# Two graph and expert layers: router logits from eight more matmul columns, routing one step earlier, and batch 7 sent in turns with the tiles given back

**Trace summary.** One profiled execution on the slowest core, in us unless ns is written; L12 is line 12 of the kernel. 1 busy time (PEld: TensorE's weight loads), 2 busy tenths in 40 slices (PEclk: granted clock), 3 DMA queues, 4 the chain that ended last, 5 costly groups with the idle time before them and its releaser, 6 DMA issues.

```text
span 919.1 us, 18083 instructions
## 1 busy us (share of the span) xinstructions
PE 738.6 (80%) x5122; PEld 547.9 (60%) x5122; DVE 717.1 (78%) x2274; ACT 454.1 (49%) x1031; POOL 575.9 (63%) x544
## 2 busy tenths in 40 slices
PE   3999999973767788948779999984498999999940
PEld 2556665542545667736345555544397999999830
DVE  5478888887857777977477888676797999999983
ACT  5345555323435454645426555543265666666620
POOL 0003777777777777777200677777787788878871
PEclk9999999975879999988799999995599999999985
DMA  9676887351135777752678897724114454536636
GB/s 353 242 303 225 294 296 278 130 162 53 47 111 142 198 206 239 214 150 84 262 268 309 312 339 292 256 76 142 45 42 135 129 159 135 153 91 194 205 119 259
DMA packets 97901, 175.74 MB, mean 191 GB/s; under 512 B 14288, under 2 KB 60368, under 8 KB 97808
## 3 DMA queue, kind: packets, MB, share of 16 engines
q1 hardware_dynamic: 79376, 134.71, 44.2%
q0 software_dynamic: 17280, 35.69, 11.2%
q10 hardware_dynamic: 1152, 4.19, 1.1%
HBM read 122.30 MB, written 52.23 MB: 190 GB/s over the span
## 4 chain that ended last, share of the span: by engine, by line
POOL 36%; PE 28%; issue 13%; DVE 11%; DMA 6%; ACT 5%; SPq 0%; POOLq 0%; ACTq 0%; DVEq 0%
POOL yq L1330 25%; PE bank L676 15%; POOL zq L1319 11%; ACT z L459 3%; PE bank L660 3%; PE bank L716 2%; PE bank L645 2%; DMA yin<-yq 2%; DMA yq<-adj,zrb 1%; PE bank L706 1%; ACT n L459 1%; PE bank L739 1%; DVE xin L981 1%; DMA zrb<-zq 1%; PE bank L830 1%
## 5 line engine op out<-in xcount | busy, mean ns | idle before, releaser
L1319 POOL DMA_INDIRECT zq<-zrow,idx x256 | 262.2, 1024 | 238.0 <-DVE tid L1115 160.5
L676 PE MATMUL bank<-adj,h 128*128 128x512 f32 x512 | 242.3, 610 | 1.1 <-DVE h L1013 1.1
L594 ACT ACTIVATE adj<-bank,b1tab 128x256 f32<-128x256 f32 x426 | 170.9, 473 | 130.1 <-PE bank L821 127.4
L821 PE MATMUL bank<-adj,w1mem 128*128 128x256 f16 x1278 | 170.5, 281 | 23.4 <-DVE adj L1258 23.4
L1330 POOL DMA_INDIRECT yq<-adj,zrb x144 | 159.1, 1105 | 43.9 <-issue 43.0
L1330 POOL DMA_INDIRECT yq<-dif,zrb x140 | 154.4, 1103 | 42.7 <-issue 41.2
L830 PE MATMUL bank<-adj,w2mem 128*128 128x256 f16 x1278 | 165.7, 276 | 0.3 <-DVE adj L1267 0.2
L821 PEld LDWEIGHTS bank<-adj,w1mem 128*128 x1278 | 121.7, 101 | 38.5 <-issue 24.1
L676 PEld LDWEIGHTS bank<-adj,h 128*128 128x128 f32 x512 | 92.8, 195 | 86.2 <-issue 77.8
L1267 DVE TENSOR_TENSOR adj<-adj 128x512 f16<-128x512 f32 (+1 forms) x142 | 136.9, 964 | 4.9
L830 PEld LDWEIGHTS bank<-adj,w2mem 128*128 x1278 | 126.0, 99 | 15.4 <-issue 0.7
(11 more groups left out here) (191 smaller groups left out, 895.1 us busy)
## 6 DMA issues: line engine op xcount, KB each, us to landing
adj<-in_adj_dram SPq DMA_DIRECT2D x60, 1024.0 KB, 10.1
zrb<-zq SPq DMA_DIRECT2D x142, 130.0 KB, 2.4
yin<-yq SPq DMA_DIRECT2D x18, 512.0 KB, 4.9
xs<-x SPq DMA_DIRECT2D x16, 512.0 KB, 7.2
xin<-xs SPq DMA_DIRECT2D x10, 512.0 KB, 5.7
adj<-yq SPq DMA_DIRECT2D x10, 512.0 KB, 4.9
xin<-in_x_dram SPq DMA_DIRECT2D x8, 512.0 KB, 5.2
zq<-zrow,idx POOLq DMA_INDIRECT x256, 3.3
```

What stands on the lines that cost most here:

```text
L594: ins = act.activation(stage[l].h32[k][:, 256 * c:256 * c + 256], hid_ps[k][c // 2][:, 256 * (c % 2):256 * (c % 2) + 256], ACT.Gelu, bias= ...
L676: ins = pe.matmul(acc[hf][:, :], h[j][:, t, 0:D], adjs[(b + l) % 2][:, t, 512 * hf:512 * hf + 512], start=(t == 0), stop=(t == T - 1))
L821: ins = pe.matmul(o, w1q[l][:, ds(e, 1), w, c * P:c * P + P], zTe[k][:, 256 * v:256 * v + 256], start=(n == 0), stop=(n == 2))
L1319: pool.indirect_dma_start(out=zq[l], out_offset=bass.IndirectOffsetOnAxis(ap=idx[b % 2][:, t, k:k + 1], axis=0), in_=zrow[b % 2][:, t, k, ...
```

**Old kernel.**

| | us |
|---|---|
| median of 3 runs | 921.25 (919.53 to 924.95) |
| the profiled execution | 920.91 |
| its span in the trace | 919.1 |
| TensorE busy | 738.6 (80%) |
| VectorE busy | 717.1 (78%) |
| GpSimd busy | 575.9 (63%) |
| ScalarE busy | 454.1 (49%) |
| GpSimd's 256 sends (L1319) | 262.2 busy, 1024 ns each |
| GpSimd's give-backs (L1330) | 159.1 and 154.4 busy, 1105 and 1103 ns each |
| sends idle before, until VectorE's `tid` (L1115) | 160.5 |

**Reference program.**

```python
def _L0_gnn_ref(x, adj, W_w, W_b, A, gate_w, gate_b):
    h = jnp.einsum('bnf,of->bno', x, W_w) + W_b
    ...
    h_prime = jax.nn.leaky_relu(jnp.einsum('bij,bjf->bif', adj, h), negative_slope=0.2)
    g = jnp.einsum('bnf,of->bno', jnp.concatenate([x, h_prime], axis=-1), gate_w) + gate_b
    coeff = jax.nn.sigmoid(g)
    return coeff * x + (1.0 - coeff) * h_prime

def _L0_ffn_ref(x, gamma, beta, Wr, br, W1, b1, W2, b2):
    xn = (x - mu) * jax.lax.rsqrt(var + EPS) * gamma + beta
    logits = jnp.einsum('bsd,de->bse', xn, Wr) + br
    top_vals, top_idx = jax.lax.top_k(logits, K)
    w = jax.nn.softmax(top_vals, axis=-1)
    ...
    # sum over the two experts of a token: w * (gelu(xn @ W1[e] + b1[e]) @ W2[e] + b2[e])

def _L1_gnn_ref(seq, adj, W, b, alpha):
    h = jnp.einsum('bni,oi->bno', seq, W) + b
    h = jnp.einsum('bnm,bmo->bno', adj, h)
    return jnp.where(h > 0, h, alpha * h)

# _L1_ffn_ref: logits = x @ Wr + br (of x before its norm), top 2, experts on
# the normed x with a scale and shift of their own per expert

x = x + _L0_gnn_ref(_layernorm(x, axis=-1), adj, ...)
x = x + _L0_ffn_ref(_layernorm(x, axis=-1), ...)
x = x + _L1_gnn_ref(_layernorm(x, axis=-1), adj, ...)
x = x + _L1_ffn_ref(_layernorm(x, axis=-1), ...)
```

**Patch.** The logits are taken from the unnormed x3: the router's matrix, with its column means taken off, is put beside the weight of the projection (`wtx`), and beside the identity with which the aggregated rows are turned back (`idx_w`), as eight more columns. x3 = x + gate * n1 + (1 - gate) * h' in layer 0, and n1 = (x - mean) / std, so the router's product with x3 is put together from the two sets of columns with std and the gate (`route_0`), and times 1/std of the second norm it is the logits (`route_1`). The second transposes, their evacuations and the logits' matmuls go; a batch is routed in the step of its second norm. x is kept in four buffers of its own, so the copy to `xc` goes. VectorE writes the rows of batch 7 and the last tables between the first expert tiles, three pieces a tile, and the empty pad rows come from ScalarE.

```diff
 # TensorE, a step of the graph
-                w = col(f"wt{l}")
+                w = wtx[l][:, :]
...
-                        if l == 0:
-                            ins = pe.matmul(pb[g % 2][:, o:o + D + 1], hT[:, t * P:t * P + P],
-                                            col("ident_gate"), start=True, stop=True)
-                        else:
-                            ins = pe.transpose(pb[g % 2][:, o:o + D], hT[:, t * P:t * P + P], ident)
+                        ins = pe.matmul(pb[g % 2][:, (t - a) * WX[l]:(t - a + 1) * WX[l]], hT[:, t * P:t * P + P],
+                                        idx_w[l][:, :], start=True, stop=True)
...
+                    if b >= 2:
+                        ranks(l, b - 2)
                     if b >= 1:
                         hp_rows(l, b - 1, (0, 1))
-                    go(2, 3)
-                    if b >= 2:
-                        t2(l, b - 2)
+                    go(2, 4)
                     if b >= 1:
                         hp_rows(l, b - 1, (2,))
-                    go(3, 5)
-                    if b >= 2:
-                        logits(l, b - 2, False)
-                    go(5, 11)
+                    go(4, 11)
                     if b < NB - 1:
                         t1(l, b + 1)
-                    if b >= 2:
-                        ranks(l, b - 2, False)
 # ScalarE, a step of the graph
                 for b in range(NB):
-                    if b >= 2:
-                        high_parts(l, b - 2)
-                        t2_evac(l, b - 2)
                     if b >= 1:
                         if l == 0:
                             gate_exp(b - 1)
                         if b < NB - 1:
                             ln1(l, b + 1)
-                    if b >= 2:
-                        routing_exp(l, b - 2)
-                    if 1 <= b < NB - 1:
-                        keep(l, (b + 1) % 2)
                     acc_evac(l, b, 0)
                     if b < NB - 1:
                         t1_evac(l, b + 1)
+                    if b >= 1:
+                        ln2(l, b - 1)
+                        high_parts(l, b - 1)
                     acc_evac(l, b, 1)
                     if b >= 1:
-                        ln2(l, b - 1)
+                        routing_exp(l, b - 1)
 # VectorE
+                def route_0(n):
+                    r1.begin(n)
+                    yield from r1.link(tt_(lgp[:, :, :], router(n % 2), bc(ka[:, :], E), ALU.mult))
+                    yield from r1.link(tt_(lgb[:, :, :], lgb[:, :, :], bc(kb[:, :], E), ALU.mult))
+                    yield from r1.link(tt_(lgp[:, :, :], lgp[:, :, :], lgb[:, :, :], ALU.add))
 ...
+                    yield from r1.link(tt_(lg[:, :, :], lgp[:, :, :], bc(ln_r[:, 1 + l, :], E), ALU.mult))
+                    yield from r1.link(tt_(lg[:, :, :], lg[:, :, :], bt(br, T), ALU.add))
 ...
                 for b in range(NB):
-                    if b >= 1:
+                    first, second = b < NB - 2, b >= 1
+                    if second:
                         hT_evac(b - 1, 1)
+                    if b >= 2:
+                        write(route_2(b - 2))
+                    if second:
                         combine(b - 1, (0, 1))
-                    if b < NB - 2:
+                    if first:
                         write(stats_1(l, b + 2))
-                    if b >= 1:
+                    if second:
                         combine(b - 1, (2,))
                         if l == 0:
                             write(gate(b - 1))
                         cmb.sync()
                         cmb.end()
-                    first, second, third = b < NB - 2, b >= 1, b >= 2
-                    write(*([route_1(b - 2)] if third else []), *([stats_2(b - 1)] if second else []))
+                        write(stats_2(b - 1), *([route_0(b - 1)] if l == 0 else []))
                     hT_evac(b, 0)
 ...
-                    beside = [route_2(b - 2), rows(b - 2)] if third else []
-                    if b < NB - 1:
-                        beside.append(h_evac(b + 1))
-                    if b - 2 == EARLY_B - 1:
-                        beside.append(first_tables(l))
-                    write(*([norms(y, b + 2, first, second, nrm[l])] if first or second else []), chain(*beside))
+                    if first or second:
+                        write(norms(y, b + 2, first, second, nrm[l]))
+                    write(*([route_1(b - 1)] if second else []), *([h_evac(b + 1)] if b < NB - 1 else []),
+                          *([first_tables(l)] if b - 2 == EARLY_B - 1 else []))
+                    if second:
+                        write(rows(b - 1))
 # VectorE, the experts
                 z_evac(0)
+                write(ranked)
                 for i in range(NTILES):
 ...
+                    for _ in range(BESIDE):
+                        next(beside, None)
 ...
             for l in range(2):
-                graph(l)
-                write(last_tables(l))
-                experts(l)
+                ranked, sent_rows = graph(l)
+                experts(l, ranked, chain(sent_rows, last_tables(l)))
 # SyncE, layer 1: the results of batch 2 are asked for ahead of the second adjacency
                 else:
                     tiles_back(0, NTILES)
+                    load_results(2, 0)
+                    load_results(2, 1)
                 load_adj(l, 1)
 # GpSimd
-                for b in range(NB):
+                for b in range(NB - 1):
                     batch_ready(b)
                     for t in range(T):
                         for k in range(TOPK):
                             send(b, t, k)
+                batch_ready(NB - 1)
                 for i in range(NTILES):
                     give_back(i)
+                    if i < T * TOPK:
+                        send(NB - 1, *divmod(i, TOPK))
```

More of the change, by code:

```diff
@@ L49 @@
 LATE = NTILES - EARLY
-NEXT_HI, NEXT_B1, NEXT_LN = 32, 46, 62
+NEXT_HI, NEXT_B1, NEXT_LN = 36, 50, (62, 67)
+XRING, BESIDE = 4, 3
 ZRING, YRING = 12, 8
@@ L74 @@
 NRM_RATE = tuple(10 + 3 * NEWTON + k for k in (0, 1))
-NRM_ALL = (NRM_RATE[0], NRM_RATE[1] + 2)
-CMB_GROUP, CMB_USED, CMB_ALL = (3, 1), (9, 3), (9 + 2 + T, 3)
-R1_LOGITS, R1_GAP, R1_ALL = 1, (9, 10), (14, 15)
+NRM_ALL = tuple(k + 1 for k in NRM_RATE)
+CMB_GROUP, CMB_USED, CMB_ALL = (4, 3), (12, 7), (12 + 4 + T, 7)
+R1_GAP, R1_ALL = (13, 10), (18, 15)
 R2_BASE, R2_ALL = 6, 10
 ZL_ALL = 4
-NPREP = 13
+NPREP = 18
+NPREP_ALL = NPREP + 8
 def moe_gnn(nc, x, adj, params, w1_0, w2_0, w1_1, w2_1, out):
@@ L109, in moe_gnn @@
         gwr, br0f, beta_b = sb("gwr", [P, E]), sb("br0f", [P, E]), sb("beta_b", [P, P])
+        WX = (D + 1 + E, D + E)
+        wtx, idx_w, biasx = ([sb(f"{n}{l}", [P, WX[l]]) for l in range(2)] for n in ("wtx", "idw", "biasx"))
         g64, nalpha = sb("g64", [P, 2, E]), sb("nalpha", [P, 1])
@@ L121, in moe_gnn @@
         zrb = sb("zrb", [P, ZRING, HALVES, ROW])
-        xin = [sb(f"xin{i}", [P, T, D]) for i in range(2)]
-        xc = [sb(f"xc{i}", [P, T, D]) for i in range(2)]
+        xin = [sb(f"xin{i}", [P, T, D]) for i in range(XRING)]
         yin = sb("yin", [P, T, TOPK, D])
@@ L128, in moe_gnn @@
         n1T, hT = sb("n1T", [P, NODES]), sb("hT", [P, NODES])
-        h = [sb(f"h{i}", [P, T, D + 1]) for i in range(2)]
+        h = [sb(f"h{i}", [P, T, WX[0]]) for i in range(2)]
         hpc = sb("hpc", [P, 2, 512])
@@ L143, in moe_gnn @@
         ln_m = sb("ln_m", [P, 2, T])
-        zs = sb("zs", [P, T])
+        std = sb("std", [P, 4, T])
+        ka, kb = sb("ka", [P, T]), sb("kb", [P, T])
+        lgp, lgb = sb("lgp", [P, T, E]), sb("lgb", [P, T, E])
         gl, ge, gc = sb("gl", [P, T]), sb("ge", [P, T]), sb("gc", [P, T])
@@ L212, in __init__ @@
                 s = lambda n: sem(f"l{l}_{n}")
-                self.x_in = [s("x_in0"), s("x_in1")]
+                self.x_in = [s(f"x_in{i}") for i in range(XRING)]
                 self.adj_in = [[s(f"adj_in{i}{c}") for c in range(4)] for i in range(2)]
@@ L217, in __init__ @@
                 self.r1, self.r2, self.zl = s("r1"), s("r2"), s("zl")
-                self.norm, self.kept = [s("norm1"), s("norm2")], s("kept")
-                self.t1_ready, self.t1_done, self.t2_ready, self.t2_done = (
-                    s("t1_ready"), s("t1_done"), s("t2_ready"), s("t2_done"))
+                self.norm = [s("norm1"), s("norm2")]
+                self.t1_ready, self.t1_done = s("t1_ready"), s("t1_done")
                 self.h_ready, self.h_done, self.acc_ready, self.acc_done = (
@@ L307, in load_rows @@
             def load_rows(l, b):
-                y, j = LY[l], b % 2
-                if b >= 2:
-                    sp.wait_ge(y.kept, b - 1)
+                y, j = LY[l], b % XRING
+                if b >= XRING:
+                    sp.wait_ge(y.cmb, CMB_ALL[l] * (b - XRING + 1))
+                if b == XRING - 1:
+                    sp.wait_ge(y.w_lo, 2 * E if l == 0 else E)
```

(117 more changed lines are left out.)

74 lines of the change are left out of this document (28 added, 46 removed).

**After the run.** The edit cost 0.81% of the run time.

The kernel became slower: 929.57 us median (928.31 to 931.01, 4 runs) against 921.37 us before, a ratio of 1.0081 (95% interval 1.0053 to 1.0108). The profiled execution's span is 928.4 us against 919.1.

A forecast was written before the change was run, and what follows sets the result against it. GpSimd was taken to bound the kernel around the change. From 921 us, 13 (layer 0), 18 (layer 1) and 2 (step and earlier loads) were subtracted: 888 us, 8 times in 10 between 872 and 908.

The forecast's parts named there:

- the waits for tile 0: Behind batch 6: sends out by about 212 and 637, then GpSimd waits for tile 0, estimated at 224 and 647.
- the sends of batches 0 to 6 come one whole graph step, about 21 us, forward: In both layers' graphs: these sends move one step earlier, about 21 us; batches 5 and 6 out by about 212 and 637.
- GpSimd bounds the kernel: From batch 5's first send GpSimd issues without a gap; an issue costs about 1.28 us in layer 0, 1.5 in layer 1.
- the change adds no issue: On GpSimd: the count stays at 48 sends and 142 give-backs per layer.
- GpSimd waits for tile 0 and 16 sends and 142 give-backs remain: From tile 0 on: layer 0 ends at 427 instead of about 440, layer 1 at 882 instead of 899.8.
- It booked the turns as a gain: Behind batch 6: tiles can go back before batch 7 is all sent, part of the 13 and 18 us gains.
- the step shrinks a little: In the graph: TensorE loses work, so a step could shrink by 2 us; with VectorE's load only a few in all.
- The forecast's way to the slower side: In the graph: the router's chain holds VectorE, next matmuls start 3 us late, sixteen times; kernel near 930; slower 0.08.
- GpSimd never waits for a tile behind tile 0: After tile 0 the sum counts only issue time, 21 + 182 us in layer 0 and 21 + 214 in layer 1.
- The earlier loads between the layers: Between layer 0 and layer 1: loads come earlier, counted together with the shorter graph step at 2 us.

**Why the prediction was wrong.**

The forecast was 888 us and a gain; measured were 929.57 us and a loss of 0.8%.

The main cause of the loss that the runs show is the order of GpSimd's work behind batch 6: of the costs of the change that a single edit took out, it is the largest, about 13 us. The change puts the give-back of tile 0 (the first expert tile) ahead of batch 7's first send, and then takes turns, one tile given back, one send. GpSimd works its program in order, so it stood at tile 0 for 9.1 us in layer 0 and 7.7 us in layer 1, while batch 7's rows were there to be sent. Shown from both sides: with that order alone the old kernel went from 921.94 to 936.95 us (+1.6%); the changed kernel with the old order took 916.39 us, 0.7% under the kernel before; and with eight of the sixteen sends in front of tile 0, and turns for the rest, 917.06 us, 0.75% under it. Those eight turns cost nothing that shows; the idle time in front of the first one is what costs.

This explains why a gain became a loss, but not why the forecast was 41.6 us off: with the old order the kernel was still 28 us above 888, and the waits for tile 0 were in the forecast, at some 12 and 10 us. The step of the prediction that failed is another: that the sends of batches 0 to 6 come one whole graph step, about 21 us, forward, with steps a little shorter than before. In layer 0 the last send of batch 6 was to be out at 212 us; it ended at 229.6. Four terms were mis-sized:

| | forecast | measured | us lost |
|---|---|---|---|
| layer 0, batch 0's sends forward | 21 | 12.2 | 8.8 |
| layer 0, six steps, batch 0's to batch 6's first send | not above the 130.9 of before | 138.7 | 7.8 |
| layer 0, GpSimd's waits for tiles behind tile 0 | 0 | 13.6 | 13.6 |
| layer 1, the same six steps | not above the 128.4 of before | 141.0 | 12.6 |

They add up to 42.8 us, of which the longer steps are 20.4; no run took the longer steps out whole. What else differed is smaller and goes both ways: the waits for tile 0 were 5 us shorter than forecast, and layer 1's issues from tile 0 on took 3.8 us longer.

Step by step:

- That GpSimd bounds the kernel and that the change adds no issue was right. An issue in layer 1 took 1.51 us after the change ((909.23 - 670.48) / 158), against 1.5 forecast (its 16 sends had been counted at layer 0's 1.28 us, 21 us in place of 24). Most of what GpSimd idled in the middle came out at the end: with the new order alone the old kernel idled 20.6 us in front of the two tiles 0 and ended 15.0 us later.
- That GpSimd waits for tile 0 and 16 sends and 142 give-backs remain was right as a sequence, and the waits came shorter than counted. What the forecast overlooked is that this wait need not be there: 16 of the 158 issues behind it were ready and could have filled it. It booked the turns as a gain. Turns gain only if GpSimd would otherwise idle, and it did not: before, it went from batch 5 to the last tile with 2.4 us of waits for tiles in both layers together.
- That the sends of batches 0 to 6 come one step, about 21 us, forward failed in size. In layer 0 batch 0's came 12.2 us forward and batch 5's 6.4 us; in layer 1 batch 5's came 4.5 us later than before. A batch's rows are now finished at the end of the step instead of inside the next, and the steps grew.
- That the step shrinks a little failed: 21.8 to 23.2 us in layer 0 and 21.6 to 23.8 in layer 1. TensorE did lose work, but in layer 0 VectorE now sets the step: it runs through without a wait but 0.3 us for ScalarE's part of the gate. With one Newton round in place of three for the roots of the norms, which leaves six of its dependent small operations out of each step, that step was 1.26 us shorter, and together with what the same edit takes from the norms between the expert tiles the kernel was 18.7 us faster than the changed kernel (910.87 us). In layer 1 the same edit shortened the step by 0.73 us. There a loop with ScalarE comes on top: ScalarE's norm waits for VectorE's combine, and VectorE then waits 2.5 us for the evacuation behind that norm (ScalarE's copy of the aggregated rows out of TensorE's result banks). Without the first of these waits, which guards nothing in layer 1 (the combine reads the normed rows in layer 0 only), the kernel took 921.49 us, beside 921.94 of the kernel before, and the step was still about 23 us; what else holds it is open.
- The forecast's way to the slower side, VectorE holding the next step's matmuls, was in the main what happened to the step, at 1.4 and 2.2 us a step instead of 3. That its 930 us agrees with the 929.57 measured is luck: the longer steps are only one of three costs, and gains stand against them.
- That GpSimd never waits for a tile behind tile 0, which the sum takes for granted, failed in layer 0, where it waited 13.6 us for its last tiles. Most of that comes from a norm of layer 1 (batch 1's) that the change puts between the last expert tiles of layer 0: with this norm back at the start of the next graph those waits fell to 0.7 us, and the kernel took 921.24 us, beside 924.03 of the kernel before (ratio 0.9984, interval 0.9962 to 1.0007), so the loss was gone.
- The earlier loads between the layers, counted with the step at 2 us, were not measured by themselves. From layer 0's last give-back to layer 1's first send it took 47.2 us after 67.5, but these 20.3 us also hold the earlier routing and the norm moved out of this stretch.

Why the dependent small operations cost that much can be read off VectorE's timeline, here a norm of layer 1 computed between expert tiles of layer 0, after:

```profile
410.80 0.17 DVE L861 TENSOR_TENSOR mv<-st 128x8 f32<-128x8 f32 x1
410.89 0.16 DVE L862 TENSOR_TENSOR mv<-st 128x8 f32<-128x8 f32 x1
410.97 0.16 DVE L863 TENSOR_TENSOR mv<-st 128x8 f32<-128x8 f32 x1
411.17 0.17 DVE L864 TENSOR_TENSOR mv<-mv 128x8 f32<-128x8 f32 x1
411.37 0.17 DVE L865 SCALAR_TENSOR_TENSOR mv<-mv 128x8 f32<-128x8 f32 x1
```

Each takes 0.17 us. The first three do not need each other and start 0.085 us apart; the fourth and the fifth each wait on the semaphore of the one ahead, and start 0.20 us after it. The kernel before wrote the norms in between routing and row copies, so that one chain could run in the other's gaps. The change writes the norm by itself and then most of the route by itself; it also adds the copies, products and sums that put the logits together. How much of layer 0's 1.4 us a step comes from which was not run.

The order and the moved norm were each taken out by themselves, the longer step only in part, and no run had all three taken out. That this would bring the forecast's 888 us is not shown.

**What to carry to other kernels.**

When an engine that bounds the kernel works one queue in order, put what is ready ahead of what has to be waited for. Turns between two kinds of work pay from the point at which both are ready, and the first turn must not come earlier. Work taken off one engine counts only until the next one sets the step, so before a step is expected to shrink, its second-busiest engine has to be summed as its queue runs, with the dependent operations at their start-to-start time and not by its busy share.

**What the runs showed of the hardware that was not expected.**

In the changed kernel's norm between the tiles, VectorE operations of 128 x 8 float32 tied by semaphores start 0.20 us apart (410.97, 411.17, 411.37) and independent ones 0.085 us apart (410.80, 410.89, 410.97), though the profile shows 0.17 us for either. The Trainium skill's page "VectorE: DVE Perf Modes", in "The DRAIN you can't avoid", says that an operation that is not held starts before the one ahead has left the pipe; the trace agrees, with 410.80, 410.89 and 410.97. The same section has eight copies take as long with a semaphore after each as with one at the end; these smaller operations, at 0.20 against 0.085 us, differ from that, and the measurement decides.
